# Thirty-five more dummy products on TensorE ahead of the attention's products

### What is the reference?

```python
xn = _layernorm(x)
x = x + attn(xn) + ffn(xn)

def attn(x):                      # x normalised a second time, with ln_g and ln_b
    q, k, v = split(xn @ w_qkv + b_qkv)
    k = k * sigmoid(xn @ w_gate + b_gate)
    q = elu(q) + 1; k = elu(k) + 1
    num = (causal(q @ k.T)) @ v
    den = sum(q * cumsum(k)) + 1e-6
    return num / den @ w_proj + b_proj

def ffn(x):                       # 8 experts, hidden width 352, the best 2 of each token
    scores = softmax(x @ gate_w.T)
    weights, which = top_k(scores, 2); weights /= sum(weights)
    y = sum over the two of weights * ((silu(x @ w1[e].T) * (x @ w3[e].T)) @ w2[e].T)
```

### What does the change do?

The constant of five dummies becomes five numbers. The dummies are products of ones by ones, 128 rows by 512 columns, bf16, into bank 6. Five stay at the start; 7 are added after the product for `gwc`, 8 after the second group's variances and before the placement counts, 12 after the products for `wvp` (behind a new wait for VectorE's third routing step, the last one to read bank 6 before the lists), and 8 between the first two groups of transposes.

```diff
-WARM_UP = 5
+WARM_UP = (5, 7, 8, 12, 8)
...
             pe.wait_ge(ones_b_set, 1)
-            for _ in range(WARM_UP):
-                nc.tensor.matmul(bank[6][:, :], ones_b[:, :], ones_b[:, :].unsqueeze(1).to_broadcast([P, 4, P]), start=True, stop=True)
+
+            def warm_up(n):
+                for _ in range(n):
+                    nc.tensor.matmul(bank[6][:, :], ones_b[:, :], ones_b[:, :].unsqueeze(1).to_broadcast([P, 4, P]), start=True, stop=True)
+
+            warm_up(WARM_UP[0])
             pe.wait_ge(centre_set, 1)
             pe.wait_ge(gw_in, 16)
             nc.tensor.matmul(bank[7][:, 0:E], centre[:, :], gw_raw[:, :], start=True, stop=True).then_inc(gwc_ready, 1)
+            warm_up(WARM_UP[1])
...
             centred_of(2)
             variance_of(1)
 
+            warm_up(WARM_UP[2])
             pe.wait_ge(member_set, 1)
...
             nc.tensor.matmul(bank[7][:, 2 * D:3 * D], bv_wide[:, :], wproj[:, :], start=True, stop=True).then_inc(wvp_ready, 1)
+            pe.wait_ge(route, 3)
+            warm_up(WARM_UP[3])
             turn_xn2(0)
+            warm_up(WARM_UP[4])
             turn_xn2(1)
             gate_of(0)
```

### What did one profiled run look like?

The page is one execution under the profiler, slowest core; times in us unless marked ns, Lnnn a source line. Parts: engine busy times, 40 slices in busy tenths (PEclk is TensorE's granted clock), DMA queues, the critical chain, the costliest instruction groups (busy, mean ns, idle before and its releaser), DMA issues. The chain is left out here.

```text
span 178.0 us, 3051 instructions
## 1 busy us (share of the span) xinstructions
PE 144.0 (81%) x1009; PEld 126.6 (71%) x1009; DVE 74.5 (42%) x230; ACT 90.1 (51%) x186; POOL 86.3 (49%) x103
## 2 busy tenths in 40 slices
PE   6399997089868873999999999999999999788000
PEld 2386776049325542999999999999999999777000
DVE  1064159901405991133232333233333225545994
ACT  2403451092249998366667566755668666302100
POOL 7020009600777200047777777777777645621800
PEclk9999999999999999699999999999999999999655
DMA  4998011138112100002111111111111100019434
GB/s 100 293 442 364 12 59 63 59 93 331 43 49 57 33 4 0 0 15 64 44 46 60 52 53 50 59 46 54 53 57 50 51 38 33 29 41 301 164 114 123
DMA packets 10400, 16.01 MB, mean 90 GB/s; under 512 B 1968, under 2 KB 6704, under 8 KB 10256
## 3 DMA queue, kind: packets, MB, share of 16 engines
q1 hardware_dynamic: 6032, 10.17, 16.5%
q0 software_dynamic: 2240, 4.59, 8.1%
q10 hardware_dynamic: 2112, 1.05, 2.0%
HBM read 11.41 MB, written 4.39 MB: 89 GB/s over the span
## 5 line engine op out<-in xcount | busy, mean ns | idle before, releaser
L848 PE MATMUL bank<-yx,wx 128*128 128x128 f32 x420 | 54.1, 280 | 1.5 <-ACT yx L469 1.5
L848 PEld LDWEIGHTS bank<-yx,wx 128*128 128x128 f32 x420 | 51.1, 197 | 1.7 <-issue 1.7
L328 POOL DMA_INDIRECT y_rows<-yx,dest x35 | 35.4, 1010 | 32.9 <-ACT yx L481 25.9
L656 DVE TENSOR_TENSOR hT<-silu,bank 128x384 f32<-128x384 f32 x35 | 19.4, 554 | 59.9 <-ACT silu L475 59.9
L322 POOL DMA_INDIRECT xs<-xn_rows,source x35 | 33.9, 970 | 19.9 <-issue 10.1
L475 ACT ACTIVATE silu<-bank 128x384 f32<-128x384 f32 x35 | 17.2, 491 | 28.0 <-PE bank L848 28.0
L858 PE MATMUL bank<-w2T,hT 128*128 (+1 forms) x210 | 29.3, 275 | 0.7 <-DVE hT L656 0.7
L452 ACT COPY wx<-w13T 128x704 f32 x35 | 27.0, 772 | 0.7 <-issue 0.7
L858 PEld LDWEIGHTS bank<-w2T,hT 128*128 128x128 f32 (+1 forms) x210 | 26.2, 191 | 0.9 <-issue 0.9
L481 ACT COPY yx<-bank 128x256 f32<-128x256 f32 (+1 forms) x35 | 12.7, 364 | 2.9 <-PE bank L858 2.0
L720 PEld LDWEIGHTS bank<-gwx,early 128*128 128x128 f32 x32 | 7.1, 332 | 4.4 <-issue 4.4
(11 more groups left out here) (138 smaller groups left out, 208.3 us busy)
## 6 DMA issues: line engine op xcount, KB each, us to landing
w13T<-in_w13T SPq DMA_DIRECT2D x1, 2816.0 KB, 11.6
early<-y_rows SPq DMA_DIRECT2D x8, 256.0 KB, 4.6
w2T<-in_w2T SPq DMA_DIRECT2D x1, 1536.0 KB, 7.1
acc<-in_x ACTq DMA_DIRECT2D x4, 256.0 KB, 7.8
early<-in_xT SPq DMA_DIRECT2D x4, 256.0 KB, 7.3
xn_rows<-xn SPq DMA_DIRECT2D x4, 256.0 KB, 2.5
out<-acc SPq DMA_DIRECT2D x8, 128.0 KB, 1.8
xs<-xn_rows,source POOLq DMA_INDIRECT x35, 2.6
```

The source lines that it names most:

```text
L328: nc.gpsimd.indirect_dma_start(out=y_rows[:, :], out_offset=bass.IndirectOffsetOnAxis(ap=dest[:, j:j + 1], axis=0), in_=yx[:, j % YR, 0:D] ...
L656: nc.vector.tensor_tensor(hT[:, j % 2, :], silu[:, j % 2, :], LIN_BANK[j % 2][:, 0:HP], ALU.mult).then_inc(hT_set, 1)
L848: last = nc.tensor.matmul(dst[j % 2][:, cs], wx[:, j % 2, w, cs], xsT(j), start=True, stop=True)
```

### What were the times without the change?

| | |
|---|---|
| time, median of 3 runs | 181.31 us (180.1 to 182.55) |
| profiled execution | 179.75 us, span 178.0 us |
| mean granted TensorE clock | 0.957 |
| TensorE matmul busy | 144.0 us, 81% |
| ScalarE busy | 90.1 us, 51% |
| GpSimd busy | 86.3 us, 49% |
| VectorE busy | 74.5 us, 42% |

### Did it help?

The kernel now needs 1.1% more time.

The changed kernel takes 183.18 us (median of 14 runs, 182.38 to 184.05), the kernel before 181.17 in the same comparison (14 runs, 179.97 to 182.55). The ratio is 1.0112, 95% interval 1.0081 to 1.0142: slower, by about 2 us.

What follows compares the result with a forecast made beforehand. It took a TensorE, VectorE and ScalarE relay up to the expert loop as the bound, with later stages fixed. Gains of 2 (counts) and 2.5 (gates to queries) made 4.5 us off 181.31: 176.8 us, range 172.5 to 182.0.

Steps and rivals of the forecast that it cites:

- What bounds the kernel: Until the expert loop a relay of TensorE, VectorE and ScalarE; the gain is how much earlier TensorE starts it at 70.86.
- TensorE works at 1.2 GHz until about 47 us: TensorE runs at 2.4 GHz only afterwards; seven dummies fill the 3.27 us input wait, raising the clock before the logits or next eight.
- The counts come 0 to 5 us earlier, 2 taken: Placement counts at 23.76: logits, centring and variances shrink from 15.3 to about 9; eight dummies on the path cost 1.8 to 3.7.
- The twelve fall into a wait: The twelve dummies fall into TensorE's 5.55 us wait, after VectorE's routing chain, which runs unchanged to 35.4.
- Gate, one-hot products, second gate and queries halve: About 4.5 us less, minus 1.8 for the last eight and a part lost where ScalarE gates groups three and four; net 2.5.
- From the gates to the loop nothing changes: From 53.9 to 70.86 us VectorE and ScalarE set the pace, so this stretch stays unchanged.
- The low clock at the loop's start: Granted clock of 0.84 and 0.74 around 68 to 76 us can move the time by a microsecond either way.
- The strongest other side: Clock falls in the logits and near 30 us; both eights take 3.7 us, 7.4 against some 4.5 gained: 184; no own chance.

### Why was the prediction wrong?

It forecast 176.8 us, in a range of 172.5 to 182.0; the kernel takes 183.18, 1.1% slower than before.

**The main cause of the loss is the block of eight dummies ahead of the placement counts.** They stand on the path from the logits through the routing to the expert loop, they run at 1.2 GHz until the last of them (3.36 us for eight), and they hold the counts back from 22.70 to 25.40 us. Taking only them out brought 183.18 down to 179.05 us (ratio to the kernel before 1.0112 to 0.9885); putting only them into the kernel before made it slower by the ratio 1.0129 (1.0026 to 1.0232), about the size of the whole change. The other 27 dummies together are a gain of 1.15% by the ratio (0.9819 to 0.9951), 0.8% by the medians of that comparison (179.05 against 180.57).

Point by point:

- *What bounds the kernel: up to the expert loop one relay of TensorE, VectorE and ScalarE, and behind that nothing changes.* Right in the main. In the profiled executions the loop started 2.06 us later, and from its third batch of products on the difference was 0.17 us; but another 1.37 us went in its first two batches. In the kernel without the first eight the loop started 2.24 us earlier than in the kernel before, and the ratio gives about the same, 2.1 us.
- *TensorE works at 1.2 GHz until about 47 us, and the seven dummies keep TensorE busy until the logits and raise its clock.* Right that they run fast, wrong that the clock stays: they took 1.90 us for seven, 0.27 each, where the first five took 0.46 each, but they were over 1.18 us before the first inputs came, and the clock fell within the logits. How soon they run fast differs between executions: with the first eight left out the same seven took 3.13 us. The Trainium skill (TensorE: Matmul & The Clock Gate, "What's actually happening") has it that the default state is throttled and activity releases the throttle; the trace agrees with that, by the two speeds of the same product.
- *The counts come 0 to 5 us earlier, 2 taken.* This is the step that failed. It counted logits, centring and variances as shrinking from 15.3 to about 9 us, and then took a middle value because the clock might fall, as these products stream few columns. It did fall: only three groups' logits were faster (1.03 to 1.26 us a group instead of 1.75, with waits for inputs of 1.02 and 0.42 us between them), and from 11 to 24 us the granted clock was 0.50. TensorE was ahead by 1.1 us (21.40 against 22.52 us), of which 0.65 is only that the first inputs landed earlier in that execution (6.52 against 7.17 us), and the eight took 3.36 us. The counts came 1.64 us later, 3.6 us worse than the term. The range of the term, 0 to 5 us earlier, did not even hold its bad case: with the clock low nothing shrinks and the eight cost the 3.7 us that the prediction itself gave as their slow price. Whether the clock fell because of the few columns or because of the waits was not separated: in every trace with the seven dummies it fell between 7.5 and 11 us, after such waits.
- *The twelve fall into a wait.* Right: 2.75 us inside the wait for the second normalised input, which came 11.64 us after the counts in both kernels.
- *Gate, one-hot products, second gate and queries halve, 4.5 us less (half of their 10.46 would be 5.2), at a price of 1.8 for the last eight; net 2.5.* The net was 0.51. Two terms were mis-sized. The eight cost 3.61 us, since the clock had fallen in 5.89 us without work. And the 32 one-hot products took 3.79 us where they had taken 3.84, at a granted clock of 1.00: their weight loads alone are busy for 3.7 to 3.8 us at either level. Gates and queries did shrink, from 6.62 to 3.98 us, 2.6 of the 4.5. That gain comes from the last eight: the trace of the kernel with only them left out shows 1.1 us less ahead of the one-hot products and 2.1 us more behind them.
- *From the gates to the loop nothing changes.* Missed by 0.85 us: in the profiled execution the clock was low again from 55 to 58 us, and the first key and value products took 1.95 and 1.91 us instead of 1.10 and 1.05. In the kernel without the first eight this stage took 7.17 us, as before.
- *The low clock at the loop's start can move by a microsecond either way.* Right in size: 1.37 us more until the third batch. As the cause of the whole loss it is ruled out. With the block of twelve made 26, and with only the last eight left out, the traces show 4.99 us there, less than the 5.08 of the kernel before, and yet spans of 181.0 and 182.2 us against 178.0, because the loop started 2.80 and 4.04 us later. How much of the changed kernel's own 2 us it holds is open, as the loop's start differs by 1.5 us between traces.
- *The strongest other side.* It named what happened to the clock, both blocks of eight slow after a fall in the logits and one in the idle stretch, with 184 us, and the range, up to 182.0, left it out. It was wrong on one point: it counted both blocks as a loss, and in the traces only the first was one.

### What carries over to other kernels?

Dummy work that is to hold the clock belongs where the engine waits anyway, and even there it need not pay: the seven in the wait for inputs alone gave 0.9983. Ahead of a result that others wait for it costs its time at the speed of that moment, which is the low one just when it is thought to be needed. Before counting a gain by a faster TensorE, compare each kind of product at the two clock levels: here the 32 one-hot products kept their time, and the others that were compared did not. And price a block of dummies by the worse state at its place, not by the mean of the two states.

### What did the runs show of the hardware that was not expected?

- TensorE's matmul row was busy for all of 12 to 24 us (4.00 of 4.00 us in each stretch) and the granted clock was 0.50 throughout; a full row did not bring it up. With the seven dummies alone the row was busy from 9 to 29 us at 0.50. With both blocks of eight left out the clock rose at 24 to 26 us (0.54, then 1.00) in the centring and variances, with no dummy ahead of it since the logits. The Trainium skill (TensorE: Matmul & The Clock Gate, "What's actually happening") says that the ratio is set by how busy the PE has been recently; measured by the busy row of this profile, that does not hold in these stages, and the measurement decides.
- Thirty-two fp16 products with a new 128x128 weight each took 3.84 us in the trace of before and 3.79 us at a granted clock of 1.00; mean weight load 151 and 149 ns. The gate's fp32 512-column products behind them went from 2.03 to 1.08 us. Why these loads keep their time (the weights are read with a stride) was not tried. It is not that every product bound by its weight loads does: the loads of the one-column fp32 products, which fill those products' time, went from 3.32 to 1.81 us for 15, and the 16 products from 3.41 to 1.90 us. Weight loads (PEld), before and after:

```profile
25.43 3.32 PEld L733 LDWEIGHTS bank<-share,square 128*128 128x128 f32 x15 [0.52 <-issue]
```

```profile
26.17 1.81 PEld L738 LDWEIGHTS bank<-share,square 128*128 128x128 f32 x15 [0.24 <-issue]
```

- 2.01 and 2.87 us without work left the transposes behind them fast (0.66 us for a group); after 5.89 us they were slow (1.12 us). The clock also fell in a stretch without idle time: from 40 to 42 us (0.95, then 0.50) within the one-hot products, in the kernel without the first eight.
- The granted clock in the trace of before reads 1.00 while TensorE is slow. Durations of one and the same product tell the level where this column does not.
